# Separate slot numbers for the last rows, and a new order of the additions, low parts and products around the first gathered tile

## The edit

The slot numbers of the last rows go to a tensor of their own, `slot_last`, and VectorE no longer waits for the earlier sends before it writes them. `hidden_lo(3)` stands ahead of `add_shared(1)`. The second half of `shared_down(3)` stands behind the turn of the first gathered tile on TensorE. On VectorE, both halves of `add_shared(3)` stand in the first two steps of the tile loop, behind the low parts of tiles 0 and 1, and `turn_margins` behind the second.

```diff
--- before.py
+++ after.py
@@ -211,7 +211,7 @@
         rank = route(2 * NE).rearrange("p (t e) -> p t e", t=2)
         slots8 = routing[:, 0:4 * NE].rearrange("p (t c e) -> p t c e", t=2, c=2)
         slot_f = route(4).rearrange("p (t c) -> p t c", t=2)
-        slot = route(4, I32)
+        slot, slot_last = route(4, I32), sb("slot_last", [P, 4], I32)
         taken = route(NE)
         iota_e = route(NE)
         token_step = route(2, I32)
@@ -641,7 +641,8 @@
 
             def send(rows, k):
 
-                pool.indirect_dma_start(slot_rows[:, :], bass.IndirectOffsetOnAxis(ap=slot[:, k:k + 1], axis=0),
+                at = slot_last if rows is xrow_last else slot
+                pool.indirect_dma_start(slot_rows[:, :], bass.IndirectOffsetOnAxis(ap=at[:, k:k + 1], axis=0),
                                         rows[:, k // 2, :], None).then_inc(routed, 16)
 
             def iteration(g, first=False, last=False):
@@ -1393,9 +1394,9 @@
                 dve.wait_ge(route_step, n * ROUTE_STEPS + 10)
                 dve.tensor_reduce(slot_f, slots8, AX.X, ALU.add).then_inc(route_step, 1)
 
-            def slot_numbers(n):
+            def slot_numbers(n, at=slot):
                 dve.wait_ge(route_step, n * ROUTE_STEPS + 11)
-                dve.tensor_copy(slot, slot_f.rearrange("p t c -> p (t c)")).then_inc(slots_done, 1)
+                dve.tensor_copy(at, slot_f.rearrange("p t c -> p (t c)")).then_inc(slots_done, 1)
 
             def residual(g):
 
@@ -1539,21 +1540,18 @@
             dve.wait_ge(dn_freed, USE_GL + 1)
             slot_parts(g)
             slot_sums(g)
-            dve.wait_ge(routed, 64 * NG)
-            slot_numbers(g)
+            slot_numbers(g, slot_last[:, :])
             add_shared(0)
             hidden_lo(2)
             dve.wait_ge(pad_done, 3)
             dve.wait_ge(pads_stored, 16 * (NE + 1 + NPAD))
             tables()
+            hidden_lo(TPS - 1)
             add_shared(1)
-            hidden_lo(TPS - 1)
             window_table()
             add_shared(2)
             dve.wait_ge(tables_done, 2)
             experts_of = dve.value_load(window[0:1, 0:1])
-            add_shared(3, (0,))
-            turn_margins()
 
             def tile_step(t, c):
                 nonlocal experts_of
@@ -1586,8 +1584,10 @@
                     dve.wait_ge(hTh_done, t)
                     dve.tensor_tensor(hsT[1][(c + 1) % 2][:, :, :], halves(bank[4 + (c + 1) % 2], 4)[:, 0:2, :],
                                       hsT[0][(c + 1) % 2][:, :, :].bitcast(F32), ALU.subtract).then_inc(hT_ready, 1)
+                if t < 0:
+                    add_shared(3, (t + 2,))
                 if t == -1:
-                    add_shared(3, (1,))
+                    turn_margins()
                 if t == 1:
                     turn_table()
                 if t >= 0 and runs(t + 2):
@@ -1903,7 +1903,7 @@
             shared_up(3)
             shared_down(1)
             shared_down(2)
-            shared_down(3)
+            shared_down(3, (0, 1))
             pe.wait_ge(tables_done, 2)
             experts_of = pe.value_load(window[0:1, 0:1])
 
@@ -1938,6 +1938,8 @@
                     for kt in range(KT):
                         done = pe.transpose(b[:, kt * P:(kt + 1) * P], rows_g[:, g, kt * P:(kt + 1) * P], ident[:, :])
                     done.then_inc(gT_filled, 1)
+                if t == -2:
+                    shared_down(3, (2, 3))
                 if runs(t - 1):
                     pe.wait_ge(tile_silu_done, t)
                     b = bank[4 + (c + 1) % 2]
```

## The computation

```python
def _L0_ffn_ref(x, ...):                       # x: layernormed output of the attention block
    shared = silu(x @ sh_up_w + sh_up_b) @ sh_down_w + sh_down_b
    scores = softmax(xf @ gate_w.T)            # 8 experts
    topk_w, topk_i = top_k(scores, 2)          # 2 experts for each row
    topk_w = topk_w / (topk_w.sum(-1) + 1e-20)
    ...
    h  = silu(einsum('nd,edh->neh', xf, up_w) + up_b)
    ye = einsum('neh,ehd->ned', h, down_w) + down_b
    y  = einsum('ned,ne->nd', ye, comb)        # comb: the two weights, 0 elsewhere
    return y + shared
x = x + tanh(g_xattn) * xattn(layernorm(x), ctx_1024)
x = x + tanh(g_ffn) * ffn(layernorm(x))
```

## Where the time went without the edit

| what | value |
|---|---|
| time, median of 3 runs | 526.12 us (525.05 to 526.55) |
| time of the profiled execution, and its span | 525.86 us, 523.8 us |
| busy over the span: TensorE, VectorE, ScalarE, GpSimd | 94%, 74%, 63%, 58% |
| mean granted TensorE clock | 0.986 of full speed |
| TensorE idle before `shared_down(3)`, which starts at 425.89 | 0.82 us, until the low parts (VectorE L1440) |
| loads of gathered tiles (L569) issued from | 427.08 |
| first gathered tile turned on TensorE (L1939) at | 429.38, after 0.36 us idle |
| first up product of the tile loop on TensorE at | 431.50, after 1.37 us idle |

### Its profile

One profiled execution on the slowest core, in us unless ns is written; L12 is line 12 of the kernel. 1 busy time (PEld: TensorE's weight loads), 2 busy tenths in 40 slices (PEclk: granted clock), 3 DMA queues, 4 the chain that ended last, 5 costly groups with the idle time before them and its releaser, 6 DMA issues.

```text
span 523.8 us, 13807 instructions
## 1 busy us (share of the span) xinstructions
PE 494.2 (94%) x3998; PEld 480.6 (92%) x3998; DVE 387.3 (74%) x1184; ACT 327.5 (63%) x1093; POOL 304.7 (58%) x349
## 2 busy tenths in 40 slices
PE   6989999999999999999999999999999989999970
PEld 5889999999999999999999999999997879999970
DVE  6667777788777778867887777687667698888860
ACT  2867656756665767576566656675676716767750
POOL 6688637445643855274456437553784444688883
PEclk9989999999999999999999999999999999999995
DMA  7920200021003000300210030004298985778863
GB/s 227 302 88 12 91 13 23 32 83 61 21 20 120 32 31 5 126 25 28 84 58 21 20 120 33 11 16 156 92 345 283 412 307 144 135 135 143 146 74 40
DMA packets 40470, 53.86 MB, mean 103 GB/s; under 512 B 4598, under 2 KB 34219, under 8 KB 39403
## 3 DMA queue, kind: packets, MB, share of 16 engines
q1 hardware_dynamic: 32400, 41.49, 24.1%
q0 software_dynamic: 8000, 11.86, 11.4%
q10 hardware_dynamic: 26, 0.01, 0.0%
HBM read 28.15 MB, written 25.21 MB: 102 GB/s over the span
## 4 chain that ended last, share of the span: by engine, by line
PE 62%; DMA 11%; DVE 11%; issue 6%; POOL 4%; ACT 3%; POOLq 1%; ACTq 0%; DVEq 0%
PE bank L1610 12%; PE bank L1611 11%; PE bank L1612 11%; DMA out_x<-norm_probs,th 9%; PE bank L1693 5%; PE bank L1705 4%; PE bank L1798 4%; PE bank L1788 4%; PE bank L1709 3%; PE bank L1696 3%; PE bank L1803 2%; DVE norm_probs L1048 2%; PE bank L1625 2%; DMA slot_rows<-spare,routing 1%; DVE nmax L1211 1%
## 5 line engine op out<-in xcount | busy, mean ns | idle before, releaser
L652 POOL TENSOR_TENSOR norm_probs<-norm_probs,rden 128x512 f32<-128x512 f32 x64 | 66.7, 1043 | 99.4 <-DVE rden L1261 99.0
L1610 PE MATMUL bank<-acts,weights 128*128 128x256 f32 x384 | 109.5, 285 | 0.0
L1611 PE MATMUL bank<-acts,weights 128*128 128x256 f32 x384 | 108.2, 282 | 0.0
L1612 PE MATMUL bank<-acts,weights 128*128 128x256 f32 x384 | 107.8, 281 | 0.0
L863 ACT ACTIVATE norm_probs<-bank,nmax 128x128 f32<-128x128 f32 x256 | 90.6, 370 | 15.9 <-DVE nmax L1211 15.4
L661 POOL TENSOR_TENSOR acts<-uf,acts 128x256 fp32r<-128x256 f32 x64 | 48.4, 757 | 56.5 <-ACT acts L834 56.4
L776 POOL DMA_INDIRECT out_x<-norm_probs,th x39 | 60.7, 1557 | 22.0 <-DMA out_x<-norm_probs,th 12.3
L1610 PEld LDWEIGHTS bank<-acts,weights 128*128 128x128 f32 x384 | 72.8, 190 | 0.1
L1612 PEld LDWEIGHTS bank<-acts,weights 128*128 128x128 f32 x384 | 72.7, 189 | 0.0
L1611 PEld LDWEIGHTS bank<-acts,weights 128*128 128x128 f32 x384 | 72.5, 189 | 0.0
L834 ACT ACTIVATE acts<-uf 128x256 fp32r<-128x256 f32 x64 | 26.8, 418 | 60.9 <-DVE uf L1201 60.7
(11 more groups left out here) (253 smaller groups left out, 1534.6 us busy)
## 6 DMA issues: line engine op xcount, KB each, us to landing
parked<-stage SPq DMA_DIRECT2D x12, 512.0 KB, 3.5
weights<-parked SPq DMA_DIRECT2D x6, 1024.0 KB, 9.9
slot_rows<-tf SPq DMA_DIRECT2D x8, 680.0 KB, 6.8
spare<-slot_rows SPq DMA_DIRECT2D x39, 136.0 KB, 3.3
xs<-in_x SPq DMA_DIRECT2D x8, 256.0 KB, 3.4
ct<-in_ctx SPq DMA_DIRECT2D x8, 256.0 KB, 2.7
stage<-in_L_ffn_up_w SPq DMA_DIRECT2D x8, 256.0 KB, 2.7
stage<-in_L_ffn_down_w SPq DMA_DIRECT2D x8, 256.0 KB, 3.0
```

The source lines that it names most:

```text
L652: pool.tensor_tensor(pr[:, s % 2], pr[:, s % 2], rden[:, s % 2, :].unsqueeze(2).broadcast_to((P, 4, P)), ALU.mult).then_inc(probs_ready, 1)
L1610: pe.matmul(ps, wts[1], mov[0], start=first, stop=False, skip_group_check=True)
L1611: pe.matmul(ps, wts[0], mov[0], start=False, stop=False, skip_group_check=True)
L1612: return pe.matmul(ps, wts[0], mov[1], start=False, stop=last, skip_group_check=True)
```

## Expected

VectorE up to tile 0's bias addition, then 39 GpSimd scatters, were taken to bound the kernel. The 1.44 us wait removed was offset by low parts and margins: bias addition 432.8 against 432.70, so 525.9 us, range 524.3 to 527.2.

## Measured

Change in run time: +0.74%.

The changed kernel takes 530.06 us (median of 6 runs, 528.07 to 531.4) against 526.08 us (6 runs, 525.05 to 526.55): ratio 1.0074, 95% interval 1.004 to 1.0108. It is slower by some 4 us, where next to no change was forecast (525.9 us). Its profiled execution took 530.04 us, span 527.9 us, mean granted clock 0.974. Ratios compare fast runs alone: one of the ten runs of the kernel with the new order alone was slow (799.83 us at a mean granted clock of 0.557) and is left out of its ratio.

A forecast was written before the change was run, and what follows sets the result against it.

The forecast's parts named there:

- the first: Last sends and tables: start about 1.4 us earlier, so the first gathered tile is turned near 428 instead of 429.4.
- this step: VectorE, tile 0: low part to 429.2, additions and second low part to 431.5, margins to 432.8, then the bias addition.
- what was to pay for it: First tile's low part moves to about 428.8 from 430.7; TensorE can start tile 0 more than a microsecond earlier.
- TensorE has slack here: TensorE in the stretch up to the first scatter: busy as it looks, it has slack; no time put on it.
- the forecast bias addition: VectorE's bias addition of tile 0: starts at about 432.8, against 432.70 before the change.
- the window table: VectorE: low parts end near 424.2, add_shared(1) of 1.5 us follows, so the table starts at 425.7, as before.
- the bound: VectorE until tile 0's first bias addition, then GpSimd's 39 scatters, 1.97 us each on average; only an earlier first scatter counts.
- The way to the other side: Last sends land no earlier, split product and second turn late, margins delay tile 0 over 1 us: 528.0 us; slower 10%.

The follow-up runs named there:

- the new order alone: Kernel before plus only the split of shared_down(3) around the first turn, with its additions and margins moved into the tile loop: 528.07 us, ratio 1.0022.
- the new order undone: Changed kernel with shared_down(3) whole ahead of the first turn, its additions and margins where they were before: 529.2 us, ratio 1.0033.
- the eight traces: One profiled run each of the kernel before, the changed kernel and six experiment kernels; 74.68 to 76.32 us from first to last scatter.

## Afterwards

### Why the prediction was wrong

The main cause of the slowdown: the first scatter, which begins a row of 39 of nearly the same length as before (74.72 us instead of 74.88), comes 3.17 us later (35.20 us instead of 32.03). Moments here are counted from the first send of the earlier rows, ahead of which both kernels do the same work. All 3.17 us are there when tile 0 gets its bias (28.37 us instead of 25.20). They have three terms, each seen apart in a run: a late tile, the margins (`turn_margins`, 1.3 us on VectorE) and the second half of `shared_down(3)` behind it, and TensorE's lower clock. The step of the prediction that failed is the first: it counted earlier sends as an earlier tile.

- **The first gathered tile is late, 0.95 us.** The prediction said that the last sends, issued 1.4 us earlier, bring the first turn forward from 429.4 to about 428. The sends were issued 1.4 us earlier, but the loads behind them were not: 19.73 us after the first send instead of 19.58, the last send taking 5.40 us to land. The DMA engines are full until near 17.8 us in the changed kernel and 17.5 us before (share 1.05 in the window from 425, 0.28 in the next), and the last send lands nearly 2 us later in both. That the earlier sends only queued longer is read from these shares; no run takes other traffic away to test it. Then the store of the second shared sums, 512 KB, which waits for the additions that the change put behind the low parts, went out at 427.01, 1.16 us ahead of the first load instead of 2.15 us, and that load took 3.10 us instead of 2.30. The Trainium skill, "DMA: Bandwidth & Descriptors", section "Issuing engines are not separate DMA queues", says that DMAs of all issuing engines run on the same 16 engines and interleave. The trace agrees: GpSimd issues the store and the sync engine the load, and the load took 0.80 us longer behind it. With the low parts put back alone (529.26 us, ratio 1.0055), the store went out 3.2 us ahead, the load took 2.30 us again, and the first turn came 1.32 us sooner. This step of the prediction failed: an earlier issue was taken for an earlier landing, and the traffic that a moved addition triggers was not in it.
- **The margins and the split product, 1.59 us.** The prediction had this step, and nearly at its size: from the first turn (near 428) to the bias addition of tile 0 (432.8) it added up 4.8 us, with the second tile, an addition and 1.3 us of margins in a row. With the new order alone, on the kernel before (528.07 us, ratio 1.0022), the tile came in time and this stretch took 4.91 us instead of 3.32, which is the 1.59 us. With 28 extra transposes in TensorE's idle time, which hold its clock up, moving the margins back ahead of the tile loop took 1.38 us of it away (4.88 to 3.50 us). What failed is what was to pay for it. The turn stood 22.83 us behind the first send, where the forecast of 428 is 20.5, so it came 2.3 us later than forecast. VectorE stood idle for 2.17 us before the tile, in which the margins used to be done.
- **The clock, 0.63 us.** The prediction said that TensorE has slack here, and put nothing on using it up. TensorE has slack, and the change turned it into one idle stretch of 3.58 us, half a product ahead of it and half behind. The granted clock then fell to 0.50, and matmuls on the chain went from 0.12 to 0.21 us apart. The Trainium skill, "TensorE: Matmul & The Clock Gate", Part 1, states two levels of the clock, 1.2 and 2.4 GHz, chosen by how busy the engine has recently been; the trace agrees, with 1.00 and 0.50. With 28 transposes in the idle time and nothing else changed, the clock stayed at 1.00 and the first scatter came 0.62 us sooner.

Against the forecast bias addition (432.8, which is 25.3 us behind the first send) the measured one is 3.07 us late: 2.33 us by the turn, 0.63 us by the clock, and 0.11 us by the stretch from the turn to it (4.91 us at the upper clock, 4.8 forecast).

0.95 + 1.59 + 0.63 = 3.17 us. With the new order undone and the earlier sends and low parts kept (529.2 us, ratio 1.0033), 1.98 us of it stayed: the tile was late (23.09 us) and the clock fell as well. In the changed kernel the margins and the clock hide each other: the margins alone moved back gave 0.63 us, the extra transposes alone 0.62 us, both together 1.94 us, and the kernel took 526.71 us, a ratio of 0.9994 to the kernel before. How whole runs got all of the loss back stays open: in the trace of that kernel the last scatter is only 0.34 us sooner than in the changed one (109.58 us instead of 109.92; 106.91 before the change). So the three terms are shown up to the first scatter; how far each reaches the end of a whole run is not.

What held: the 1.44 us wait ahead of the slot numbers went away; 1.24 us of it came back ahead of the low parts (1.3 forecast), since their high parts wait for the second shared products; the window table starts, once the 0.94 us by which the whole execution was late are taken off, at 425.69 us, as forecast (425.7); and the scatter stage kept its length (74.72 us after, 74.88 before). So for this change the bound was read rightly, and the time ahead of it wrongly. That a sooner first scatter also brings the end forward by as much does not hold in general: from first to last scatter the eight traces took 74.68 to 76.32 us. The way to the other side that the prediction named, sends that land no earlier and the margins in the way, is what came, with the clock and the store on top; it was priced at 528.0 us and held for unlikely.

The rest of the 4 us of the medians, 0.8 us, is not explained by the traces from the first send on: in the profiled pair 0.94 us stand ahead of it, where both kernels do the same work, and they may be chance.

### What to carry to other kernels

Work that is moved out of a wait can only help if that wait's own releaser comes sooner: look at the DMA share of the windows before counting an earlier send as an earlier landing, and ask of every moved addition which store it releases and what that store will run beside. Small work of a busy engine is best left where the engine must wait anyway; put behind the awaited data, it lands on the critical path at full price. Work held back on TensorE to bridge a wait does not bridge it if it stands behind the wait in program order; then it only lengthens the idle time, and may cost the clock as well. And follow a gain to the last instruction of the trace: here some 1.9 us at the first scatter were 0.34 us at the last in one kernel and 0.85 us in another.

### What the runs showed of the hardware

- The clock's fall does not follow from the length of one idle stretch alone. After 2.42 us it fell (the order around the first tile undone, with 0.90 us more idle time shortly after), after 2.52 us it did not (low parts back), and after 3.58 us (changed kernel) and 3.64 us (margins back) it did. It fell 0.3 to 1.2 us after TensorE had resumed, worked out from the mean clock of the window in which it fell, so the work behind the wait paid for it.
- A stretch of 28 transposes of the identity, 3.25 us with no other work, kept the granted clock at 1.00.
- The kernel before took from 523.91 to 529.99 us in 31 runs. Among the eight traces the first send of the earlier rows stands between 404.28 and 408.44 us, though all do the same work until then. The granted clock of the first 50 us was 1.00 where it came at 404.28 and 406.32, and 0.90 where it came at 407.48, 407.98 and 408.44: the spread is older than the stage studied. The clock may be part of it, but not all: the kernel before had 0.97 and 407.50.
